# Capped attention: fp32r parts for the scores, and the division by the key sums as a factor per token behind the output product

## The reference, cut to what the change touches

The model has six stages; the change lies in the capped attention of the second layer: 16 heads of 64, two sequences of 1024 tokens.

## Time and profile before

| what | value |
|---|---|
| measured time, median of 3 | 3444.0 us |
| profiled execution, its own time | 3455.23 us |
| its span in the profile | 3453.4 us |
| TensorE busy, whole span | 3084.5 us (89%) |
| VectorE busy | 2514.4 us (73%) |
| GpSimd busy | 2451.2 us (71%) |
| ScalarE busy | 2011.8 us (58%) |

### The profile page before, as it was taken

One profiled execution on the slowest core, in us unless ns is written; L12 is line 12 of the kernel. 1 busy time (PEld: TensorE's weight loads), 2 busy tenths in 40 slices (PEclk: granted clock), 3 DMA queues, 4 the chain that ended last, 5 costly groups with the idle time before them and its releaser, 6 DMA issues. The chain is left out here.

```text
span 3453.4 us, 93397 instructions
## 1 busy us (share of the span) xinstructions
PE 3084.5 (89%) x39684; PEld 1998.1 (58%) x39684; DVE 2514.4 (73%) x3458; ACT 2011.8 (58%) x3086; POOL 2451.2 (71%) x1630
## 2 busy tenths in 40 slices
PE   7999988978989899988898898999679999999899
PEld 3444444457767677776776676777434444444387
DVE  5666666657787787777778777777467777777677
ACT  4555555536666666666666666666346666666522
POOL 5444444469999998999889899998257777777600
PEclk8999999999999999999999999999889999999999
DMA  1000000022223222222322322222100000000001
GB/s 63 6 6 6 6 6 6 6 57 81 61 68 90 63 62 67 82 62 70 89 61 60 89 64 59 73 61 61 29 8 4 4 4 4 4 4 1 3 21 29
DMA packets 88955, 138.27 MB, mean 40 GB/s; under 512 B 19808, under 2 KB 36064, under 8 KB 87776
## 3 DMA queue, kind: packets, MB, share of 16 engines
q1 hardware_dynamic: 88544, 132.31, 14.2%
HBM read 30.53 MB, written 1.05 MB: 9 GB/s over the span
## 5 line engine op out<-in xcount | busy, mean ns | idle before, releaser
L1311 POOL TENSOR_TENSOR b_rn<-b_ss,minus_half 128x16 f32<-128x16 f32 x192 | 562.3, 2928 | 6.1
L510 POOL TENSOR_TENSOR a_prob<-a_prob,a_scale 128x1024 f32<-128x1024 f32 (+1 forms) x192 | 278.5, 1468 | 387.7 <-DVE a_scale L577 206.3
L1299 POOL TENSOR_TENSOR b_t<-b_t 128x1024 f32<-128x1024 f32 x192 | 456.8, 2379 | 125.4 <-DVE b_t L1152 123.5
L1775 ACT ACTIVATE c_prob<-c_psS 128x2048 f32<-128x2048 f32 x128 | 240.3, 1878 | 237.4 <-DVE c_pairs L1888 130.8
L1316 POOL TENSOR_TENSOR b_hat<-b_t,b_rn 128x1024 f32<-128x1024 f32 x192 | 365.7, 1905 | 13.7
L1815 POOL TENSOR_TENSOR c_acc<-c_acc,c_pairs 128x1024 f32<-128x1024 f32 x96 | 228.1, 2376 | 84.1 <-DVE c_pairs L1888 84.1
L446 ACT ACTIVATE a_prob<-a_psS,a_nmax 128x512 f32<-128x512 f32 (+3 forms) x384 | 219.8, 581 | 113.8 <-DVE a_nmax L551 112.5
L829 PE MATMUL b_psC<-ident,b_hat 128*128 128x128 f32 x1536 | 231.5, 282 | 58.5 <-ACT b_hid L1057 23.5
L1633 PE MATMUL c_psS<-c_Q,c_K 64*128 64x512 f32 x1032 | 261.8, 626 | 1.3 <-ACT c_Q L1763 0.8
L551 DVE TENSOR_REDUCE a_nmax<-a_psS 128x2 f32<-128x1024 f32 (+1 forms) x193 | 183.0, 948 | 105.1 <-PE a_psS L319 82.2
L1644 PE MATMUL c_psO<-c_prob,c_V 128*64 128x512 f32 x1024 | 246.8, 601 | 11.6 <-DVE c_heads L1877 11.6
(11 more groups left out here) (254 smaller groups left out, 7868.8 us busy)
## 6 DMA issues: line engine op xcount, KB each, us to landing
b_win<-b_v SPq DMA_DIRECT2D x576, 128.0 KB
b_win<-b_v SPq DMA_DIRECT2D x384, 64.0 KB
b_w_raw<-in_b_wqkv SPq DMA_DIRECT2D x5, 1536.0 KB, 7.8
b_wo<-in_b_wo SPq DMA_DIRECT2D x6, 512.0 KB, 3.4
e_w_gu<-in_e_gate_up SPq DMA_DIRECT2D x18, 128.0 KB, 2.0
b_w<-in_b_w SPq DMA_DIRECT2D x6, 341.0 KB, 3.3
a_wb<-in_a_wqkv SPq DMA_DIRECT2D x9, 192.0 KB, 2.3
a_wa<-in_a_wqkv SPq DMA_DIRECT2D x9, 192.0 KB, 2.3
```

What stands on the lines that cost most here:

```text
L510: nc.gpsimd.tensor_tensor(prob[:, i % 4, :, c * CH:c * CH + n], prob[:, i % 4, :, c * CH:c * CH + n], spread(scale[:, i % 2, c, :], 2, n), ...
L1299: nc.gpsimd.tensor_tensor(t1[:, x, :], t1[:, x, :], t2[:, x, :], ALU.add).then_inc(pchain, 1)
L1311: nc.gpsimd.tensor_tensor(rn[:, x, :], ss[:, x, :], m.minus_half[:, 0:H], ALU.pow).then_inc(pchain, 1)
L1775: nc.scalar.activation(prob[:, i % 2, :, :, :], psS[:, :, :, :], ACT.Tanh, scale=1.0 / SOFTCLAMP)\
```

```diff
-        Q = sb("Q", [P, N])
-        K = sb("K", [P, N])
+        Q_hi = sb("Q_hi", [P, N], F32R)
+        Q_lo = sb("Q_lo", [P, N], F32R)
+        K_hi = sb("K_hi", [P, N], F32R)
+        K_lo = sb("K_lo", [P, N], F32R)
         prob = sb("prob", [P, 2, 2, 2, QW])
         pairs = sb("pairs", [P, 2, 2, QW])
         acc = sb("acc", [P, 2, 2, QW])
-        heads = sb("heads", [P, QW])
-        rec = sb("rec", [P, QW])
-        OT = sb("OT", [P, QW])
+        OT = sb("OT", [P, 2, QW])
+        rec = sb("rec", [P, 2, 8])
         psS = ps("psS", [P, 2, 2, QW])
         psO = ps("psO", [P, QW])
         psP = ps("psP", [P, 2, BANK])
+        psK = ps("psK", [P, 2, 8])
...
-                    pe.wait_ge(pp_out, use(g, i, 0) - 3)
+                    pe.wait_ge(pp_out, use(g, i, 0) - 2)
                 elif i % HALF == 2:
                     pe.wait_ge(pp_out, use(g, i, 0) - 1)
                 for k in range(2):
                     keys = slice(b * S + (2 * kp + k) * P, b * S + (2 * kp + k + 1) * P)
-                    for e in range(2):
-                        h = slice(64 * e, 64 * e + 64)
-                        last = nc.tensor.matmul(psS[:, k, e, :], K[h, keys], Q[h, b * S + qh * QW:b * S + (qh + 1) * QW],
-                                                start=True, stop=True)
+                    queries = slice(b * S + qh * QW, b * S + (qh + 1) * QW)
+                    for x, (keys_part, queries_part) in enumerate(((K_hi, Q_hi), (K_lo, Q_hi), (K_hi, Q_lo))):
+                        for e in range(2):
+                            h = slice(64 * e, 64 * e + 64)
+                            last = nc.tensor.matmul(psS[:, k, e, :], keys_part[h, keys], queries_part[h, queries],
+                                                    start=x == 0, stop=x == 2)
                 last.then_inc(s_ps, 1)
...
-            def key_sums(n, u, g, v):
-
-                bank(n)
+            def key_sums(g, v):
+
                 pe.wait_ge(sum_done, START + (KP - 1) * (g * UNITS + v))
+                pe.wait_ge(rec_done, unit(g, v) - 1)
                 if (g, v) == (0, 0):
                     pe.wait_ge(cleared, START + 2)
                 for e in range(2):
-                    last = nc.tensor.matmul(psP[64 * e:64 * e + 64, u % 2, :], m.ones[:, 0:64], acc[:, (v + 1) % 2, e, :],
-                                            start=True, stop=True)
-                last.then_inc(pp_ps, 1)
+                    for t in range(4):
+                        last = nc.tensor.matmul(psK[:, (v + 1) % 2, 4 * e + t:4 * e + t + 1],
+                                                acc[:, (v + 1) % 2, e, t * P:(t + 1) * P], m.ones[:, 0:1], start=True, stop=True)
+                last.then_inc(k_ps, 1)
 
             def project_out(n, u, g, v):
-                bank(n)
-                pe.wait_ge(ot_ready, unit(g, v) + 1)
+
+                bank(n + 1)
+                pe.wait_ge(heads_done, unit(g, v))
                 if v < 2:
                     pe.wait_ge(wo_in, START + (g + 1 + v) * 16)
                 for t in range(4):
-                    last = nc.tensor.matmul(psP[:, u % 2, t * P:(t + 1) * P], OT[:, t * P:(t + 1) * P], wo[:, :],
-                                            start=True, stop=True)
-                last.then_inc(pp_ps, 1)
+                    for e in range(2):
+                        h = slice(64 * e, 64 * e + 64)
+                        last = nc.tensor.matmul(psP[:, (u + e) % 2, t * P:(t + 1) * P], OT[h, (v + 1) % 2, t * P:(t + 1) * P],
+                                                wo[h, :], start=True, stop=True)
+                last.then_inc(pp_ps, 2)
...
-                        key_sums(use(g, i, 2), 2, g, 2 * half)
+                        key_sums(g, 2 * half)
+                        project_out(use(g, i, 2), 2, g, 2 * half)
                     elif p == 2:
-                        queries_keys(use(g, i, 4), 4, b, 3)
...
-                        key_sums(use(g, i, 9), 9, g, 2 * half + 1)
+                        key_sums(g, 2 * half + 1)
+                        project_out(use(g, i, 9), 9, g, 2 * half + 1)
...
-                    elif p == 3:
-                        project_out(use(g, i, 7), 7, g, 2 * half)
...
-                    elif p == 7:
-                        project_out(use(g, i, 13), 13, g, 2 * half + 1)
...
-            def divide(reciprocal, projected):
-                pool.wait_ge(pp_out, reciprocal + 1)
-                pool.wait_ge(pp_ps, projected)
-                nc.gpsimd.tensor_tensor(OT[:, :], heads[:, :], rec[:, :], ALU.mult).then_inc(ot_ready, 1)
...
-                v.tensor_scalar((Q, K)[x][:, cols], psP[:, u % 2, :], fac[:, x:x + 1], None, ALU.mult)\
-                    .then_inc(pp_out, 1)
+                v.tensor_scalar((Q_hi, K_hi)[x][:, cols], psP[:, u % 2, :], fac[:, x:x + 1], None, ALU.mult)\
+                    .then_inc(upper_done, 1)
+                uppers[0] += 1
+                dve.wait_ge(upper_done, START + uppers[0])
+                v.scalar_tensor_tensor(out=(Q_lo, K_lo)[x][:, cols], in0=psP[:, u % 2, :], scalar=fac[:, x:x + 1],
+                                       in1=(Q_hi, K_hi)[x][:, cols], op0=ALU.mult, op1=ALU.subtract).then_inc(pp_out, 1)
...
             def unit_out(g, n):
                 dve.wait_ge(pv_ps, START + g * SLOTS + KP * (n + 1))
-                dve.wait_ge(ot_ready, unit(g, n) + 1)
-                v.tensor_copy(heads[:, :], psO[:, :]).then_inc(heads_done, 1)
+                v.tensor_copy(OT[:, n % 2, :], psO[:, :]).then_inc(heads_done, 1)
...
-            def reciprocals(n, u, g, l):
-                dve.wait_ge(pp_ps, n + 1)
-                dve.wait_ge(ot_ready, unit(g, l))
-                v.reciprocal(rec[:, :], psP[:, u % 2, :]).then_inc(pp_out, 1)
-
-            def add_out(n, u, l):
-                dve.wait_ge(pp_ps, n + 1)
-                tiles = slice((l - 1) % UNITS * 4, (l - 1) % UNITS * 4 + 4)
-                v.tensor_tensor(m.x[:, tiles, :], m.x[:, tiles, :], psP[:, u % 2, :].rearrange("p (t f) -> p t f", f=D),
-                                ALU.add).then_inc(pp_out, 1)
+            def reciprocals(g, l):
+                dve.wait_ge(k_ps, unit(g, l) + 1)
+                v.reciprocal(rec[:, (l + 1) % 2, :], psK[:, (l + 1) % 2, :]).then_inc(rec_done, 1)
+
+            def add_out(n, u, g, l):
+
+                dve.wait_ge(pp_ps, n + 2)
+                dve.wait_ge(rec_done, unit(g, l) + 1)
+                for e in range(2):
+                    for t in range(4):
+                        tile = (l - 1) % UNITS * 4 + t
+                        last = v.scalar_tensor_tensor(out=m.x[:, tile, :], in0=psP[:, (u + e) % 2, t * P:(t + 1) * P],
+                                                      scalar=rec[:, (l + 1) % 2, 4 * e + t:4 * e + t + 1], in1=m.x[:, tile, :],
+                                                      op0=ALU.mult, op1=ALU.add)
+                    last.then_inc(pp_out, 1)
+                    if e == 0:
+                        dve.wait_ge(pp_out, n + 1)
...
-                    reciprocals(use(g, i, 2), 2, g, 2 * half)
+                    reciprocals(g, 2 * half)
+                    add_out(use(g, i, 2), 2, g, 2 * half)
                     add_pair(g, i + 1)
...
-                    reciprocals(use(g, i, 9), 9, g, 2 * half + 1)
+                    reciprocals(g, 2 * half + 1)
+                    add_out(use(g, i, 9), 9, g, 2 * half + 1)
                     add_pair(g, i + 5)
```

More of the change, by code:

```diff
@@ L1590, in capped_attention @@
         psP = ps("psP", [P, 2, BANK])
+        psK = ps("psK", [P, 2, 8])
         names = ("s_ps tanh_done exp_done pv_ps pair_done sum_done heads_done pp_ps pp_out sq_done "
-                 "red_done ss_done rn_done hat_done ot_ready factor_done cleared rchain").split()
+                 "red_done ss_done rn_done hat_done k_ps rec_done upper_done factor_done cleared rchain").split()
         (s_ps, tanh_done, exp_done, pv_ps, pair_done, sum_done, heads_done, pp_ps, pp_out, sq_done,
-         red_done, ss_done, rn_done, hat_done, ot_ready, factor_done, cleared, rchain) = sems = [sem(name) for name in names]
+         red_done, ss_done, rn_done, hat_done, k_ps, rec_done, upper_done, factor_done, cleared, rchain) = sems = [sem(name) for name in names]
         g_in, w_in, wo_in = m.g_in, m.w_in, m.c_wo_in
@@ L1610, in _ @@
             for g in range(0, PAIRS):
-                sp.wait_ge(pp_ps, use(g, 0, 8))
+                sp.wait_ge(pp_ps, use(g, 0, 4))
                 sp.dma_start(wo[:, :], d["c_wo"][bass.ds(g, 1)].rearrange("g f d -> (g f) d")).then_inc(wo_in, 16)
@@ L1719, in _ @@
                     elif p == 1:
-                        key_sums(use(g, i, 2), 2, g, 2 * half)
+                        key_sums(g, 2 * half)
+                        project_out(use(g, i, 2), 2, g, 2 * half)
                     elif p == 2:
-                        queries_keys(use(g, i, 4), 4, b, 3)
+                        queries_keys(use(g, i, 5), 5, b, 3)
```

(66 more changed lines are left out.)

## The result

| what | before | after |
|---|---|---|
| measured time, median of 5 runs each | 3444.0 us | 3481.81 us (3474.59 to 3486.89) |
| ratio to before, 95% interval | | 1.0101 (1.0077 to 1.0124) |
| span in the profile | 3453.4 us | 3480.0 us |

The kernel became 37.8 us slower. The forecast was 3426 us, with a range up to 3470.

The account below looks back on a forecast made before the run. The prediction took TensorE to bound the capped attention: scores 3.5 us less and small products 2.4 more in eight slots leave -1.1, 16 times: -18 us from 3444.0, so 3426 us, range 3395 to 3470.

Parts of the forecast that it names:

- Step 1: Middle of the capped attention: TensorE, busy 262 of 272 us, sets the pace, so only its blocks count.
- Step 2: Score blocks: 1.99 us becomes 1.55 with both heads side by side, 0.44 less a slot, 3.5 less in eight slots.
- the feared 2.93 us: Score block if the halves do not overlap in fp32r: 0.94 us more a slot, about 3564 us; slower overall: chance 0.30.
- Step 3: Key sums and output product: each grows by 0 to 1.2 us, taken as 0.6, together 2.4 in eight slots.
- Step 4: Waits for both banks may cost some of the gain, no size given; VectorE's work nearly even, little of it counting.
- the forecast's -1.1: TensorE's net in eight slots: scores 3.5 us less against small products 2.4 more.
- the 18 us: Whole-stage gain forecast: -1.1 us in eight slots, 16 times.

## Why the prediction was wrong

**The main cause.** The kernel became 37.8 us slower because TensorE's granted clock falls to 0.50 behind the new key sums, sixteen one-column records in a row, as a rule where TensorE has waited for GpSimd's sum ahead of them. The granted clock in the middle of the stage was 0.94 after the change and 1.00 before. A half here is eight slots, in which the key sums of two units are made; there are 16 halves, and 5.8 of them lie in the 272 us that were read. A loss of 0.06 in 272 us is 16.3 us, so a half loses 2.8 us, about 45 us in 16 halves. When TensorE was given three products, whose result nothing reads, in the idle time ahead of the key sums, the clock came back to 1.00 and the kernel took 3441.5 us, 0.9976 of the time before in place of 1.0101. With seven of the eight key-sum products left out and the wait kept the clock was 1.00 as well, and the time 3394.8 us, of which the products left out are part.

**Step 1, TensorE sets the pace: right for the kernel before, but not by much.** It was busy for 262 of 272 us. With the fp32r parts alone its busy time fell to 248 us and the kernel took 3449.1 us against 3448.7, no gain: by the waits that grew, the order of VectorE's and GpSimd's work, with a 3.36 us reciprocal in it, lay right behind. A busy share of 96% says which engine limits, and nothing of how near the next one is.

**Step 2, the score blocks get 0.44 us shorter: right in kind, the saving a third too large.** The two heads do run side by side in fp32r, so the feared 2.93 us did not come; a block took 1.59 us from start to start in place of 1.92, 0.33 less, 2.6 us in a half. The forecast set all five steps between the pairs of products at 0.23 us, and the first takes 0.34 in the trace. The Trainium skill (TensorE: Matmul & The Clock Gate, "The mechanism") says that products on different row groups overlap; the trace agrees, with twelve fp32r records in 1.59 us.

**Step 3, the small products grow by 0.6 us each: their sum was about right, the parts were not.** The key sums grew by 0.97 us, from 0.91 to 1.88, within the forecast's bounds of 0 to 1.2, and the output product not at all, 1.09 us in both kernels, for sixteen half-height records as for eight full-height ones. Together that is 1.9 us in a half, where the forecast had 2.4.

**Step 4, the waits.** The wait for GpSimd ahead of the second unit's key sums grew from 0.75 to about 1.55 us, and the wait of the value products for VectorE's copy, 0.8 us once in a half, went. They cancel. VectorE's work, forecast as nearly even, became less (174.37 of 272 us busy in place of 202.59), which bought nothing by itself.

**The step that failed** is the one that is not there: the clock was taken as it was, 1.00. The terms above give -2.6 + 1.9 + 0.8 - 0.8 = -0.7 us in a half, close to the forecast's -1.1; measured was 46.72 - 44.60 = +2.12. The difference is 2.8 us, the same as the granted clock gives by itself, as far as its two digits go. In the whole stage the 34 us of 16 longer halves were in part made up by its start, 88.2 us in place of 96.9 up to the fourth key sums, of which the forecast had nothing. With the idle time filled a half took 44.32 us, 0.28 less than before the change, although about half a microsecond more of TensorE's time was spent there than the wait had taken (2.04 us of products against 1.55). So without the falls the change would have come out a little ahead, as forecast, though by less than the 18 us: the kernel with the idle time filled gained 0.24%, 8 us.

**Why the idle time is not the cause by itself.** With the parts alone TensorE idled 1.85 us ahead of full-width key sums, and in 14 of 15 halves the clock stayed at 1.00. With the division moved and the scores left in fp32, the clock fell to 0.50 behind key sums that had no gap ahead at all, in five of 16 halves, and the kernel took 3483.8 us, as slow as with the whole change. The Trainium skill (TensorE: Matmul & The Clock Gate, "HAM oscillation — how this bites in real kernels") puts falls in the midst of a kernel down to waits in which TensorE idles; here the clock also fell behind one-column products without a wait, so the measurement decides. The wait goes with most of the falls: in the changed kernel the second unit lost its clock in all 16 halves, with a wait of 1.5 to 1.6 us, and the first unit, without one, in one of 16 (the same output product took 2.01 us in a second unit and 1.09 in a first); with the scores left in fp32 a wait of 0.41 to 0.48 us went with a fall in 15 of 16. First and second units differ in the blocks around them too, so the share of the wait in this is not separated.

**What stays open** is why, of key sums without a wait and with the same instructions around them, some lose the clock and others do not. With the second unit's key sums moved behind the value products, where they meet no wait, those kept the clock in all 16 halves, but the first unit's, whose place was not changed, lost it in eight of 16 in place of one (0.97 over the stretch). That kernel took 3434.8 us.

**What the parts gained in the changed kernel** was mostly taken by the wait and the clock: the scores of a half are 2.6 us shorter, but TensorE arrives earlier at the key sums, and the wait for GpSimd's sum grew from about 0.45 us with fp32 scores to about 1.55; the clock was 0.96 with fp32 scores and 0.94 with the parts. A half took 47.5 us with fp32 scores and 46.7 with the parts, and the times of the two kernels can't be told apart (1.0108 and 1.0101 of before).

## What to carry to other kernels

A product that loads weights for a single column costs TensorE its loads (sixteen took 1.88 us here) and may cost the clock of the blocks behind it, above all where the engine waits ahead of them; when work on TensorE is reshaped into such products, price the blocks behind them at both clock levels, and read the granted clock of short stretches around them first of all. A busy engine that suddenly needs twice the time for an unchanged block is the sign: the value products went from 1.94 to 3.68 us. And before counting a gain on the limiting engine, look at which wait would end next to last: here a saving of 0.33 us in each of 128 slots brought nothing by itself.

## What the runs showed of the hardware

- TensorE's clock can fall to 0.50 without an idle moment ahead: in the kernel with the division alone it stood at 0.50 from 2823.5 us, behind sixteen one-column records, after 27 us in which TensorE was busy throughout.
- Adding products made a kernel faster: with three products of 384 columns in each half it took 0.9976 of the time before in place of 1.0101.
- The same key sums, with the same instructions around them and no wait, lost the clock in one of 16 halves of one kernel and in eight of 16 of another, which differ only in where the other unit's key sums and output product and two transposes stand.
- Sixteen half-height records of the output product, a head on each half of the rows, took as long as eight full-height ones: 1.09 us.
- Sixteen records of one column took 1.88 us, 0.12 us each, twice the time of the four full-width records that they replaced (0.91 us).
